# Weight copies in bf16, token halves in turn, and a last pass by tile in a transformer layer

**Profile.** How to read it: one execution, slowest core, us unless ns; L and a number is a source line. 1 busy time by engine, 2 the same in 40 slices (tenths; PEclk the granted TensorE clock), 3 DMA queues, 4 the chain that set the end, 5 groups by cost and what they waited for, 6 DMA issues and landing times.

```text
span 2579.0 us, 36843 instructions; the slowest of 8 cores (2569.1 to 2579.0 us)
## 1 busy us (share of the span) xinstructions
PE 2372.6 (92%) x13465; PEld 1099.5 (43%) x13465; DVE 971.0 (38%) x1945; ACT 802.6 (31%) x868; POOL 103.3 (4%) x200
## 2 busy tenths in 40 slices
PE   7999999998998999999999999999984799999991
PEld 3344444443444444444444444444434354444440
DVE  0566666313324555655556610010025510001015
ACT  4100000000018888888888800000025500000023
POOL 2000000000000000000000000000000000000000
PEclk9999999999999999999999999999996799999996
DMA  9899999468910000000004055334558364444439
GB/s 154 138 138 147 146 145 161 84 107 153 164 34 1 2 2 2 2 2 1 2 1 67 2 90 89 67 66 80 85 99 167 83 103 70 70 70 70 76 102 316
DMA packets 35210, 216.27 MB, mean 84 GB/s; under 512 B 5472, under 2 KB 5472, under 8 KB 11616
## 3 DMA queue, kind: packets, MB, share of 16 engines
q0 software_dynamic: 27792, 177.19, 42.9%
q1 hardware_dynamic: 7248, 36.73, 4.3%
HBM read 365.89 MB, written 25.19 MB: 152 GB/s over the span
## 4 chain that ended last, share of the span: by engine, by line
PE 81%; ACT 5%; DMA 4%; DVE 4%; issue 3%; DVEq 2%; POOL 0%; ACTq 0%; POOLq 0%; SPq 0%
PE ps L724 16%; PE ps L502 16%; PE ps L781 15%; PE ps L597 8%; PE ps L652 7%; PE ps L565 6%; ACT P L1217 3%; PE ps L630 3%; PE ps L532 2%; DMA XT<-XTO 2%; DMA XRA<-XOWN 1%; PE ps L616 1%; DVEq L975 1%; PE ps L606 1%; DMA OUT<-OST 1%
## 5 line engine op out<-in xcount | busy, mean ns | idle before, releaser
L1217 ACT ACTIVATE P<-ps 128x1024 bf16<-128x1024 f32 (+1 forms) x576 | 524.5, 951 | 98.0 <-PE ps L597 84.9
L781 PE MATMUL ps<-W,Q 128*128 128x512 bf16 x2048 | 446.7, 380 | 0.0
L724 PE MATMUL ps<-W,Q 128*128 128x512 bf16 x2048 | 443.3, 380 | 0.0
L502 PE MATMUL ps<-XT,WQ 128*128 128x512 bf16 x1920 | 424.8, 381 | 1.2 <-DMA WQ<-WQ 1.2
L597 PE MATMUL ps<-Q,KF 128*128 128x512 bf16 (+15 forms) x1536 | 323.3, 313 | 36.2 <-ACT P L1217 23.7
L652 PE MATMUL ps<-P,VF 128*128 128x512 bf16 (+15 forms) x1536 | 322.5, 312 | 1.8 <-ACT VF L1205 1.3
L781 PEld LDWEIGHTS ps<-W,Q 128*128 128x128 bf16 x2048 | 200.6, 98 | 242.1 <-issue 2.3
L724 PEld LDWEIGHTS ps<-W,Q 128*128 128x128 bf16 x2048 | 200.6, 98 | 242.1 <-issue 1.5
L502 PEld LDWEIGHTS ps<-XT,WQ 128*128 128x128 bf16 x1920 | 183.0, 98 | 228.7 <-issue 19.4
L977 DVE RECIPROCAL RZ<-ps 128x128 f32<-128x128 f32 x256 | 245.2, 958 | 60.0 <-PE ps L665 41.4
L597 PEld LDWEIGHTS ps<-Q,KF 128*128 128x128 bf16 x1536 | 114.2, 97 | 203.1 <-issue 147.0
(11 more groups left out here) (125 smaller groups left out, 1443.9 us busy)
## 6 DMA issues: line engine op xcount, KB each, us to landing
W<-WO POOLq DMA_DIRECT2D x32, 1024.0 KB, 8.6
W<-BW POOLq DMA_DIRECT2D x32, 1024.0 KB, 10.1
WQ<-WQ POOLq DMA_DIRECT2D x30, 1024.0 KB, 10.2
XS<-XB POOLq DMA_DIRECT2D x24, 1024.0 KB, 10.6
XR<-XTB POOLq DMA_DIRECT2D x24, 1024.0 KB, 12.1
OUT<-OST SPq DMA_DIRECT2D x16, 1024.0 KB, 7.3
XT<-XTO POOLq DMA_DIRECT2D x16, 512.0 KB, 32.5
X1D<-Y SPq DMA_DIRECT2D x8, 1024.0 KB, 7.5
```

What stands on the lines that cost most here:

```text
L502: mm = pe.matmul(bank(t, b0 + e), t.WQ[hd % 3][:, c * 128:(c + 1) * 128], t.XT[:, c * 1024 + e * 512:c * 1024 + (e + 1) * 512], start=(c = ...
L724: mm = pe.matmul(bank(t, half * 4 + tt), t.Q[:, q + tt * 128:q + (tt + 1) * 128], w[:, (c % 8) * 512:(c % 8 + 1) * 512], start=(c == 0), s ...
L781: mm = pe.matmul(bank(t, half * 4 + tt), t.Q[:, q + tt * 128:q + (tt + 1) * 128], w[:, (c % 8) * 512:(c % 8 + 1) * 512], start=(c == 0), s ...
L1217: s.activation(t.P[n % NPR][:, 0:wid], t.PS[j % 2][:, 0:wid], AF.Exp, scale=SCALE).then_inc(t.exp_rdy, 1)
```

**Starting point.**

| what | before |
|---|---|
| time, median of 3 (lowest to highest) | 2576.89 us (2576.08 to 2577.27) |
| profiled execution: its time, its span | 2580.0 us, 2579.0 us (core 2) |
| TensorE busy | 2372.6 us (92%) |
| VectorE, ScalarE busy | 971.0 us (38%), 802.6 us (31%) |
| bytes moved by DMA, mean rate | 216.27 MB, 84 GB/s |
| attention, 780 to 1480 us: TensorE, ScalarE, DMA busy | 651.63 us, 570.30 us, 4% |
| 1935 to 1990 us: TensorE busy, granted clock | 23.29 us, 0.60 |
| 1990 to 2140 us: TensorE busy, granted clock | 128.15 us, 0.89 |
| 2550 to 2579 us: TensorE busy, DMA busy | 0 us, 80% |

**Reference program.**

```
a  = LN(x)
q  = a Wq^T;  (kc | vc) = a (Wk_down | Wv_down)^T;  k, v = kc Wk_up^T, vc Wv_up^T
y  = softmax(causal(q k^T / sqrt(128))) v  Wo^T          # Wo 4096 x 4096
x1 = x + LN(y)
u  = LN(x1)
g  = softmax of the two largest of u gate_W^T (28 experts), 0 elsewhere
f  = u base_W^T + (2 g * (u lora_A^T)) lora_B            # base_W 4096 x 4096, 28 experts of rank 8
out = x1 + LN(f)
```

**Change tried.**

- After the last load of the key/value stage, GpSimd's queue issues transfers from DRAM to DRAM that cast Wo, the core's own rows of x, lora_A with gate_W, lora_B and base_W to bf16 copies (WOC, XOC, AGC, BMC, BWC).
- Wo and FFN are 32 passes in the order: Wo for half 0, Wo for half 1, FFN for half 0, FFN for half 1. Every weight piece is loaded once per half from the bf16 copies, by SyncE's queue, into four buffers. The passes use the two groups of four PSUM banks in turn.
- Half 0's transposes and LoRA-A products stand inside Wo's passes of half 1, half 1's inside FFN's passes of half 0.
- x1 is kept without the mean of x (it is taken from the shift of LN(y), and put back in the shift of the last norm), and FFN reads x1 without normalising it: the last LN absorbs the scale, with its eps multiplied by x1's variance, and the gate's logits are scaled.
- Half 0's output is normalised, summed and stored during FFN's passes of half 1. The very last pass goes tile by tile, and each of its tiles is normalised, summed with x1 (still in SBUF) and stored as it ends.

The core of the diff, lines added:

```diff
--- before.py
+++ after.py
+    internal = lambda name, shape, dt: nc.dram_tensor(name, shape, dt, kind="Internal").ap()
+    t.X1D = internal("X1D", [4, 128, DM], BF16)
+    t.MXD = internal("MXD", [1024], F32)
+    t.WOC, t.BWC = internal("WOC", [32, 128, 4096], BF16), internal("BWC", [32, 128, 4096], BF16)
+    t.AGC, t.BMC = internal("AGC", [2, 128, 16 * 252], BF16), internal("BMC", [8, 128, 1024], BF16)
+    t.XOC = internal("XOC", [8, 128, DM], BF16)
...
+def pass_of(stage, half, oc):
+    return stage * 16 + half * 8 + oc
+
+
+TRANS = {pass_of(st, 1 - st, 1 + k): (4 * st + k) for st in range(2) for k in range(4)}
+LORA = {pass_of(0, 1, 5): 0, pass_of(1, 0, 5): 1}
+
+
+def weight_stream():
+
+    out, freed, used = [], [], 0
+    for p in range(32):
+        stage, oc = p // 16, p % 8
+        for q in range(4):
+            out.append(("WO" if stage == 0 else "BW", oc * 4 + q))
+            if stage == 0 and q == 3:
+                freed.append(("y_mm", 4 * (p + 1)))
+            else:
+                used += 1
+                freed.append(("w_mm", used))
+            if p in LORA and q == 0:
+                out += [("AG", 0), ("AG", 1)]
+                used += 1
+                freed += [("w_mm", used), ("h_mm", LORA[p] + 1)]
+    return out, freed
+
+
...
+    for n in range(32):
+        g.dma_start(out=t.WOC[n], in_=t.WO[n]).then_inc(t.woc_st[n // 4], 16)
+    for tile in range(8):
+        g.dma_start(out=t.XOC[tile], in_=t.XOWN[tile * 128:(tile + 1) * 128, :]).then_inc(t.xoc_st, 16)
+    for k in range(2):
+        g.dma_start(out=t.AGC[k], in_=t.AG[k]).then_inc(t.agc_st, 16)
+    for oc in range(8):
+        g.dma_start(out=t.BMC[oc], in_=t.BM[oc]).then_inc(t.bmc_st, 16)
+    for n in range(32):
+        g.dma_start(out=t.BWC[n], in_=t.BW[n]).then_inc(t.bwc_st[n // 4], 16)
+
+
+    g.wait_ge(t.xoc_st, 128)
+    g.wait_ge(t.z_mm, 128)
+
...
+    def lora_out(p, tt):
+        half, b = p // 8 % 2, (p - 16) % 2
+        if tt == 0:
+            pe.wait_ge(t.bm_ld[b], 16 * ((p - 16) // 2 + 1))
+        q = half * 512 + tt * 128
+        pe.matmul(bank(t, p % 2 * 4 + tt), t.HST[:, q:q + 128], t.BMS[b][:, 0:512], start=False, stop=False)
+        pe.matmul(bank(t, p % 2 * 4 + tt), t.HST[0:96, 1024 + q:1024 + q + 128], t.BMS[b][0:96, 512:1024],
+                  start=False, stop=True).then_inc(t.f_mm, 1)
+
+    for p in range(31):
+        other = (1 - p % 2) * 4
         for c in range(32):
             if c % 8 == 0:
+                wload(FIRST[p, c // 8])
             if p == 0 and (c == 0 or c >= 28):
                 pe.wait_ge(t.on_rdy, 2 * max(c, 27) + 1)
             for tt in range(4):
+                if c == 0:
+                    evicted(p, tt)
+                mm = product(p, c, tt)
+                if c == 31 and p < 16:
                     mm.then_inc(t.y_mm, 1)
+            if c % 8 == 7 and (c < 31 or p >= 16):
                 mm.then_inc(t.w_mm, 1)
+            if p in TRANS and c == 8:
+                others_evicted(p)
+                transposes(TRANS[p], other)
+            if p in LORA and c == 7:
+                others_evicted(p)
+                lora_rows(LORA[p], FIRST[p, 0] + 1, other)
+            if p in LORA and c == 26:
+                gated_rows(LORA[p], other)
+        if p >= 16:
+            for tt in range(4):
+                lora_out(p, tt)
+    for tt in range(4):
+        evicted(31, tt)
         for c in range(32):
+            if tt == 0 and c % 8 == 0:
+                wload(FIRST[31, c // 8])
+            product(31, c, tt)
+        lora_out(31, tt)
...
+        v.wait_ge(t.mx_st, 16)
...
+    def y_norm_factors(no, half):
+
+        sm, var = aggregate(no, range(half * 4, half * 4 + 4))
+        v.tensor_single_scalar(sm[:, 8:12], var, EPS, AL.add).then_inc(t.lv_rdy, 1)
+        bias = shift(no, 4)
+        if half == 0:
+            v.wait_ge(t.mx_ld, 32)
+        v.tensor_tensor(bias, bias, t.MX8[:, half * 4:half * 4 + 4], AL.subtract).then_inc(t.lr_rdy, 1)
...
+    def f_norm_factors(no, tiles):
+
+
+        sm, var = aggregate(no, tiles)
+        n = len(tiles)
+        v.tensor_tensor(sm[:, 8:8 + n], var, t.VE8[:, tiles[0]:tiles[0] + n], AL.add).then_inc(t.lv_rdy, 1)
+
+    def f_norm_shift(no, tiles):
+        bias = shift(no, len(tiles))
+        v.tensor_tensor(bias, bias, t.MX8[:, tiles[0]:tiles[0] + len(tiles)], AL.add).then_inc(t.lr_rdy, 1)
+
+    def final(tile, hf):
+        cols = slice(hf * 2048, (hf + 1) * 2048)
+        v.wait_ge(t.fn_rdy, 2 * tile + hf + 1)
+        if tile < 4:
+            if hf == 0:
+                v.wait_ge(t.x1_ld[tile % 2], 16 * (tile // 2 + 1))
+            if tile > 0:
+                v.wait_ge(t.outa_st[hf], 16 * tile)
+            x, out = t.X1R[tile % 2], t.OSTA[hf]
+        else:
+            k = (tile - 4) * 2 + hf
+            if k in (0, 6):
+                v.wait_ge(t.outa_st[0], 64)
+                v.wait_ge(t.outa_st[1], 64)
+            x, out = t.Y[tile], t.OSTB[k]
+        v.tensor_tensor(out[:], x[:, cols], t.F[tile][:, cols], AL.add).then_inc(t.out_rdy, 1)
+
...
+    for p in range(24, 31):
+        for tt in range(4):
+            f_statistics(p, tt)
+    for tt in range(4):
+        one = [4 + tt]
+        f_statistics(31, tt)
+        f_norm_factors(5 + tt, one)
+        f_norm_shift(5 + tt, one)
+        if tt > 0:
+            final(3 + tt, 1)
+        final(4 + tt, 0)
+    final(7, 1)
...
+    def f_norm(no, tile):
+        sm, k = group(no), tile % 4 if tile < 4 else 0
+        s.wait_ge(t.lr_rdy, 3 if tile < 4 else tile)
+        for hf in range(2):
+            cols = slice(hf * 2048, (hf + 1) * 2048)
+            s.activation(t.F[tile][:, cols], t.F[tile][:, cols], AF.Identity, bias=sm[:, 20 + k:21 + k],
+                         scale=sm[:, 16 + k:17 + k]).then_inc(t.fn_rdy, 1)
...
+    def freed(n):
+        kind, count = FREED[n]
+        if kind == "y_mm":
+            sp.wait_ge(t.y_mm, count)
+        elif kind == "h_mm":
+            sp.wait_ge(t.h_mm, count)
+        else:
+            sp.wait_ge(t.w_mm, count)
+
+    def lora_b(k):
+        if k == 0:
+            sp.wait_ge(t.bmc_st, 128)
+            sp.wait_ge(t.on_rdy, 64)
+        if k >= 2:
+            sp.wait_ge(t.f_mm, 4 * (k - 1))
+        sp.dma_start(out=t.BMS[k % 2][:], in_=t.BMC[k % 8]).then_inc(t.bm_ld[k % 2], 16)
+
+    sp.wait_ge(t.k_mm, 32)
+    sp.wait_ge(t.v_mm, 32)
+    for n, (kind, i) in enumerate(STREAM):
+        if n >= 4:
+            freed(n - 4)
+        if kind == "WO":
+            sp.wait_ge(t.woc_st[i // 4], 64)
+            sp.dma_start(out=t.W[n % 4][:], in_=t.WOC[i]).then_inc(t.w_ld[n % 4], 16)
+        elif kind == "AG":
+            sp.wait_ge(t.agc_st, 32)
+            sp.dma_start(out=t.W[n % 4][:, 0:4032], in_=t.AGC[i]).then_inc(t.w_ld[n % 4], 16)
+        else:
+            sp.wait_ge(t.bwc_st[i // 4], 64)
+            sp.dma_start(out=t.W[n % 4][:], in_=t.BWC[i]).then_inc(t.w_ld[n % 4], 16)
+        if n == FIRST[14, 1]:
+            lora_b(0)
+            lora_b(1)
...
```

More of the change, by code:

```diff
@@ L166, in tensors @@
     t.fn_rdy, t.out_rdy = S("fn_rdy"), S("out_rdy")
-    t.x1_ld = [S("x1_ld%d" % i) for i in range(4)]
-    t.out_st = [S("out_st%d" % i) for i in range(6)]
+    t.x1_ld = [S("x1_ld0"), S("x1_ld1")]
+    t.outa_st = [S("outa_st0"), S("outa_st1")]
+    t.outb_st = S("outb_st")
     return t
@@ L302 @@
 INVERSE = inverse_steps()
[L307 to L322, removed]
+def pass_of(stage, half, oc):
[18 more added lines that the diff above has]
+    return out, freed
+STREAM, FREED = weight_stream()
+FIRST = {}
+for _n, _e in enumerate(STREAM):
+    if _e[0] != "AG":
+        FIRST[(len(FIRST) // 4, len(FIRST) % 4)] = _n
 SUMS = list(range(28)) + [32, 28, 33, 29, 34, 30, 35, 31]
@@ L414, in lora_b @@
[L414 to L434, removed]
@@ new lines, in gpsimd_program, with residual, reload @@
+    for n in range(32):
+        g.dma_start(out=t.BWC[n], in_=t.BW[n]).then_inc(t.bwc_st[n // 4], 16)
+    g.wait_ge(t.xoc_st, 128)
+    g.wait_ge(t.z_mm, 128)
+    def residual(tile):
+        if tile > 0:
+            g.wait_ge(t.x1_rdy, tile)
+        g.dma_start(out=t.XRA[:], in_=t.XOC[tile]).then_inc(t.xa_ld, 16)
+    def reload(tile):
+        if tile < 2:
+            g.wait_ge(t.x1_rdy, 8)
+        else:
+            g.wait_ge(t.out_rdy, 2 * (tile - 1))
+        g.wait_ge(t.x1_st[tile], 16)
+        g.dma_start(out=t.X1R[tile % 2][:], in_=t.X1D[tile]).then_inc(t.x1_ld[tile % 2], 16)
@@ new lines, in store @@
+    def store(tile):
+        for hf in range(2):
+            g.wait_ge(t.out_rdy, 2 * tile + hf + 1)
+            g.dma_start(out=t.OUT[tile * 128:(tile + 1) * 128, hf * 2048:(hf + 1) * 2048],
+                        in_=t.OSTA[hf][:]).then_inc(t.outa_st[hf], 16)
+    residual(0)
+    for tile in range(4):
+        residual(tile + 1)
+        g.wait_ge(t.x1_rdy, tile + 1)
+        g.dma_start(out=t.X1D[tile], in_=t.Y[tile][:]).then_inc(t.x1_st[tile], 16)
+    for tile in range(5, 8):
```

(326 more changed lines are left out.)

227 lines of the change are left out of this document (42 added, 185 removed).

**Effect.** New time over old: 0.9595, so faster.

| | before | after |
|---|---|---|
| time, median | 2577.08 us (2576.08 to 2578.66, 4 runs) | 2471.47 us (2469.41 to 2477.97, 3 runs) |
| profiled execution: its time, its span | 2580.0, 2579.0 us (core 2) | 2471.47, 2470.3 us (core 4) |
| ratio | | 0.9595, 95% interval 0.9576 to 0.9613 |

The change made the kernel 4.05% faster.

A forecast was written before the change was run, and what follows sets the result against it. From attention on, TensorE was taken to bound the kernel, with two holes: the change from Wo to FFN and the end. 2579 - 78 + 5 - 33 + 4 = 2477 us of span, about 2475 us of time, range 2453 to 2512.

The forecast's parts named there:

- the 78 us of waits and lowered clock between Wo and FFN: Wo/FFN section: 78 us of its 1,039 us are waits and lowered clock, all to go under the other half's passes.
- The work in that stretch: Wo and FFN at full pace: passes of 442 and 470 us, LoRA-A 32, transposes 17, in all 961 us.
- 4 MB per pass: Wo and FFN: loading every bf16 weight twice needs 4 MB per 27.6 us, about 150 GB/s, which plain loads should manage.
- The last weight piece: Last pass: its last piece is freed late, a new cost of perhaps 5 us.
- The tail: After the last matmul: only one tile remains, so 52.6 us become about 20, saving 33.
- The bf16 copies made during attention: Attention: 76 MB of copies take about 530 of its 700 us at 144 GB/s, with 4 us added for disturbance.
- The rival: Attention: half-rate copies (1,060 us) saturate DMA, delay instruction loading, stretch 700 us by a sixth; near 2600 us; slower: 0.05.

**Why the prediction was right.**

The forecast was 2475 us by way of a span of 2477; measured were 2471.5 us and 2470.3. It was right by its mechanism, with several terms a few us off that partly cancelled.

- **The cause, as forecast.** It said that the 78 us of waits and lowered clock between Wo and FFN would vanish under the passes of the other token half. The stretch became 78.8 us shorter: TensorE's waits there fell from 65.5 to 4.8 us, the rest is clock. That the order does it, and not less work, was shown by letting TensorE wait for the other half's x1 before going on: with that one edit the kernel took 2557.4 us, 86 more, of which 81 lie in this stretch. Putting the dropped ScalarE pass over x1 back, under cover, cost nothing measurable (ratio 0.958 against 0.9595).
- **The work in that stretch: forecast 961 us, measured 955.5 without its waits.** The sum took both LoRA-A blocks at 16 us, from a block that had run at a granted clock of 0.87 (13.9 us each after), and the transposes at 2.1 us a tile (1.8 after). Those some 6.7 us too many made room for the 4.8 us of waits that stayed, so that 78 and 78.8 us agree so closely is partly luck.
- **Order and copies are one change.** The forecast said 4 MB per pass are easy for plain loads. They took half of DMA's time. With casts straight from f32, and half 0's loads and stores moved to the other queue for it, the same order kept DMA 84 to 92% busy and took 2510.5 us, 39 us more: the copies are not overhead but what keeps the preparation shorter than its cover.
- **The last weight piece: forecast +5 us, measured 0.** The forecast let the last pass wait 5 us for its last weight piece, which is freed late; that pass goes tile by tile and so needs all four pieces in its first 7 us. The piece's buffer is released after the last base_W matmul of the pass before, and that pass's LoRA matmuls (1.75 us) still follow; with the 5.2 us before the piece is needed there are about 7 us, and these loads landed in 5.3 to 6.0. No gap shows in the last pass's first tile, but the room was narrow.
- **The tail: forecast 52.6 to about 20 us, measured 15.3.** The sum was too careful at both ends: eviction, statistics and factors took 3.3 us instead of 5, the last store landed 5.2 us after its sum instead of 8; normalising and sums between them took 6.8 us instead of 6.1. With the last pass in the old order, all four tiles in each step, the tail was 35.3 us, so the order by tile is worth 20 us; the other 17 are not tested by themselves.
- **The bf16 copies made during attention: forecast 530 us at 144 GB/s and +4 us of time; measured some 750 us at about 110 GB/s and +7.4 us.** The rate was taken from casts that end in SBUF; casts from DRAM to DRAM were slower. They still ended at about 1462 us, and the first copy of base_W was loaded at 1943 us. The rival, copies that saturate DMA and delay attention, was right about the saturation (1.00 for 720 us) but not about the price: without the weight copies attention ended about 8 us earlier (medians of eight cores), where the rival had a sixth of 700. That instruction loading was what waited is not shown; the trace has TensorE waiting 7.6 us in 25 short pieces for nothing that it names.

Together: +7.4 - 78.8 - 37.3 = -108.7 us of span, where the forecast had +4 - 73 - 33 = -102.

**What to carry to other kernels.**

Where a stage needs all of a row before the next can start (a norm, a gate, a transpose), split the rows in two and let one part's matmuls run over the other part's preparation; price it by the waits and the lowered clock in that stretch alone, not by busy shares. Loading the weights twice pays if the bytes are made cheap first, in a stretch whose DMA is idle. Check the cover by its longest chain, residual loads included, since a DMA that is merely busy can push that chain out from under it.

**What the runs showed of the hardware.**

- A cast from f32 to bf16 cost about twice the DMA time of a plain bf16 load of the same result: 150 GB/s at a DMA share of 0.84 in Wo's first half without copies, 153 GB/s at 0.43 with them.
- With the copies filling DMA, the first four weight loads of 1 MB, from SyncE's other queue, took 41 to 105 us to land, against a median of 5.9 us. They had been issued 134 us before they were needed.
- DMA kept full by copies cost attention, which before had DMA only 4% busy, about 8 us in 700 (Wo's first matmul, medians of eight cores: 1494.2 us with the weight copies, 1486.0 us without).
